# Causal row maxima: diagonal blocks of four query tiles in one masked group, the blocks ahead of the diagonal in groups without a mask

## What was changed

Per pair of heads there is now one group (`w == DIAGONAL`) that holds the four diagonal blocks of the four query tiles side by side in a bank. It has 8 score matmuls of 128 columns, and a mask of 8 matmuls whose moving operand is repeated over the four blocks (512, 384, 256 and 128 columns for each head). The three other groups of a pair hold query tile w + 1 against the keys ahead of its diagonal block, (w + 1) x 128 of them, with no mask. The columns of scores, of masks and of reductions per pair are as many as before.

The two partial maxima of query tiles 1 to 3 are joined by a new small VectorE operation per unit (`whole_maxima`), and the join waits for it. The order of pairs and tiles over the 8 groups is another, and so is the order of the heads in the first four score tiles. The places of groups among score tiles stay.

```diff
-TILE_ORDER = (0, 3, 2, 1)
-GROUP_PAIRS = (1, 0, 1, 1, 0, 1, 0, 0)
-GROUP_TILES = tuple(TILE_ORDER[GROUP_PAIRS[:g].count(GROUP_PAIRS[g])] for g in range(GROUPS))
+GROUP_PAIRS = (1, 0, 0, 1, 0, 1, 0, 1)
+GROUP_TILES = (0, 3, 0, 3, 1, 2, 2, 1)
+MASK_BLOCKS = tuple(range(P // HROWS))
+DIAGONAL = 3
...
+def row_products(core, u, g, banks):
...
+    blocks = [(i, i * P, (i + 1) * P, i * P) for i in range(NTB)] if w == DIAGONAL else [(w + 1, 0, (w + 1) * P, 0)]
+    for i, lo, hi, at in blocks:
         for k in range(2):
             j = 2 * pair + k
+            last = nc.tensor.matmul(banks[:, k, at:at + hi - lo], core.q_stack[head_rows(j), c, b * S + i * P:b * S + (i + 1) * P],
+                                    core.k_stack[head_rows(j), c, b * S + lo:b * S + hi], start=(at == 0),
+                                    stop=(w != DIAGONAL), tile_position=(HROWS * j, 0), skip_group_check=True)
...
+def row_mask(core, g, banks, blocks=MASK_BLOCKS):
...
+    for r in blocks:
+        for k in range(2):
+            j = 2 * pair + k
+            upper = core.row_masks[head_rows(j), 1, r, HROWS * r:P]
+            last = nc.tensor.matmul(banks[:, k, :].rearrange("p (i n) -> p i n", n=P)[:, :, HROWS * r:P],
+                                    core.row_masks[head_rows(j), 0, r, :],
+                                    upper.unsqueeze(1).to_broadcast([HROWS, NTB, P - HROWS * r]), start=False,
+                                    stop=(r == MASK_BLOCKS[-1]), tile_position=(HROWS * j, 0), skip_group_check=True)
...
+def whole_maxima(core, u):
+
+    place = core.minus_max[:, u % 2, 1:NTB, ONE_ROW:P:HROWS]
+    return core.nc.vector.tensor_tensor(place, place, core.ahead_max[:, u % 2, :, :], ALU.min)
...
+    HEADS = (2, 0, 1, 3, 0, 1, 2, 3, 0, 1, 2, 3)
...
             def turn_maxima(u):
-                pe.wait_ge(*max_ready.at(GROUPS * u))
+                pe.wait_ge(*maxima_whole.at(u))
...
+                    if groups and quarter == 2:
+                        dve.wait_ge(*max_ready.at(GROUPS * (u + 1)))
+                        whole_maxima(core, u + 1).then_inc(*maxima_whole.up(1))
```

More of the change, by code:

```diff
@@ L1002 @@
 GROUPS = 2 * NTB
-TILE_ORDER = (0, 3, 2, 1)
-GROUP_PAIRS = (1, 0, 1, 1, 0, 1, 0, 0)
-GROUP_TILES = tuple(TILE_ORDER[GROUP_PAIRS[:g].count(GROUP_PAIRS[g])] for g in range(GROUPS))
+GROUP_PAIRS = (1, 0, 0, 1, 0, 1, 0, 1)
+GROUP_TILES = (0, 3, 0, 3, 1, 2, 2, 1)
+MASK_BLOCKS = tuple(range(P // HROWS))
+DIAGONAL = 3
 def head_rows(j):
     return slice(HROWS * j, HROWS * (j + 1))
-def row_scores(core, u, g, banks):
+def row_products(core, u, g, banks):
     nc = core.nc
[L1018 to L1024, removed]
+    b, c, pair, w = u // NC, u % NC, GROUP_PAIRS[g], GROUP_TILES[g]
+    blocks = [(i, i * P, (i + 1) * P, i * P) for i in range(NTB)] if w == DIAGONAL else [(w + 1, 0, (w + 1) * P, 0)]
+    for i, lo, hi, at in blocks:
@@ L1025, in row_scores @@
         for k in range(2):
             j = 2 * pair + k
-            last = nc.tensor.matmul(banks[:, k, i * P + HROWS * r:(i + 1) * P], core.row_masks[head_rows(j), 0, r, :],
-                                    core.row_masks[head_rows(j), 1, r, HROWS * r:P], start=False,
-                                    stop=(r == P // HROWS - 1), tile_position=(HROWS * j, 0))
-    return last
+            last = nc.tensor.matmul(banks[:, k, at:at + hi - lo], core.q_stack[head_rows(j), c, b * S + i * P:b * S + (i + 1) * P],
+                                    core.k_stack[head_rows(j), c, b * S + lo:b * S + hi], start=(at == 0),
+                                    stop=(w != DIAGONAL), tile_position=(HROWS * j, 0), skip_group_check=True)
@@ new lines, in row_products @@
+    return last
+def row_mask(core, g, banks, blocks=MASK_BLOCKS):
+    nc = core.nc
+    pair = GROUP_PAIRS[g]
+    for r in blocks:
[6 more added lines that the diff above has]
+                                    stop=(r == MASK_BLOCKS[-1]), tile_position=(HROWS * j, 0), skip_group_check=True)
+    return last
@@ L1033, in row_maxima, with row_scores @@
+def row_scores(core, u, g, banks):
+    last = row_products(core, u, g, banks)
+    return row_mask(core, g, banks) if GROUP_TILES[g] == DIAGONAL else last
 def row_maxima(core, u, g, banks):
-    pair, i = GROUP_PAIRS[g], GROUP_TILES[g]
+    pair, w = GROUP_PAIRS[g], GROUP_TILES[g]
     first = ONE_ROW + 2 * pair * HROWS
-    return core.nc.vector.tensor_reduce(core.minus_max[:, u % 2, i, first:first + HROWS + 1:HROWS],
-                                        banks[:, :, 0:(i + 1) * P], AX.X, ALU.max, negate=True)
+    if w == DIAGONAL:
+        return core.nc.vector.tensor_reduce(core.minus_max[:, u % 2, :, first:first + HROWS + 1:HROWS].rearrange("p i k -> p k i"),
+                                            banks.rearrange("p k (i n) -> p k i n", n=P), AX.X, ALU.max, negate=True)
+    return core.nc.vector.tensor_reduce(core.ahead_max[:, u % 2, w, 2 * pair:2 * pair + 2],
+                                        banks[:, :, 0:(w + 1) * P], AX.X, ALU.max, negate=True)
@@ L1054, in project_heads @@
     LENT = {2 * NC + 3: 4, 3 * NC + 2: 7}
-    with core.stage("project_heads", 12) as (block, (product, parts_ready, whole_ready, high_ready, low_ready, stacked, out_by_scalar,
-                                  out_by_vector, v_ready, v_out, rows_ready, max_ready, *_)):
+    with core.stage("project_heads", 13) as (block, (product, parts_ready, whole_ready, high_ready, low_ready, stacked, out_by_scalar,
+                                  out_by_vector, v_ready, v_out, rows_ready, max_ready, maxima_whole, *_)):
         def row_banks(g):
@@ L1076, in emptied @@
                 engine.wait_ge(*out_by_scalar.at(sum(not by_vector(m) for m in range(n + 1))))
-        heads = Heads(emptied, product, v_out, max_ready)
+        heads = Heads(emptied, product, v_out, max_ready, maxima_whole)
         @block.tensor
@@ L1208, in _, with __init__ @@
                         evacuate(dve, n)
+            dve.wait_ge(*max_ready.at(GROUPS))
+            whole_maxima(core, 0).then_inc(*maxima_whole.up(1))
     return heads
 class Heads:
-    def __init__(self, emptied, product, v_out, max_ready):
-        self.emptied, self.product, self.v_out, self.max_ready = emptied, product, v_out, max_ready
+    def __init__(self, emptied, product, v_out, max_ready, whole_ready):
+        self.emptied, self.product, self.v_out, self.max_ready, self.whole_ready = emptied, product, v_out, max_ready, whole_ready
     def unit_in(self, engine, u):
@@ L1225, in values_in, with first_whole_in @@
         engine.wait_ge(*self.v_out.at(B))
+    def first_whole_in(self, engine):
+        engine.wait_ge(*self.whole_ready.at(1))
     def first_maxima_in(self, engine, n=GROUPS):
@@ L1247, in self_attention @@
     VALUE_PARTS = ((0, 0, S // 2), (0, S // 2, S), (1, P, S), (3, 3 * P, S), (2, 2 * P, S))
+    PARTS_BEHIND = {(0, 0): (1,), (0, 1): (2,), (1, 0): (3,), (1, 1): (4,)}
     EARLY_GROUPS = 2
@@ L1256, in place_of_turn @@
         return 0 if u == 0 else (TILES + 1) * u - 2
-    with core.stage("self_attention", 16) as (block, (rows_ready, max_ready, max_turned, max_added, scores_ready, exp_ready, masked,
+    with core.stage("self_attention", 17) as (block, (rows_ready, max_ready, max_turned, max_added, scores_ready, exp_ready, masked,
                                   attended_raw, raw_out, raw_turned, rsum_ready, attended_ready,
-                                  kv_ready, spread, product, evacuated, *_)):
+                                  kv_ready, spread, product, evacuated, maxima_whole, *_)):
         if fold is not None:
@@ L1314, in emptied, with rows @@
                     pe.wait_ge(*exp_ready.at(before - min((before + 1) // (TILES + 1), UNITS - 1)))
-            def maxima(u, g):
+            def rows(u, g):
                 n = group(u, g)
@@ L1326, in maxima, with mask @@
                     pe.wait_ge(*max_ready.at(n - 1))
-                row_scores(core, u, g, row_banks(n)).then_inc(*rows_ready.up(1))
+                last = row_products(core, u, g, row_banks(n))
+                if GROUP_TILES[g] != DIAGONAL:
+                    last.then_inc(*rows_ready.up(1))
+            def mask(u, g, blocks=MASK_BLOCKS):
+                if GROUP_TILES[g] != DIAGONAL:
+                    return
+                last = row_mask(core, g, row_banks(group(u, g)), blocks)
+                if blocks[-1] == MASK_BLOCKS[-1]:
+                    last.then_inc(*rows_ready.up(1))
+            def maxima(u, g):
+                rows(u, g)
+                mask(u, g)
             def join_maxima(u):
@@ L1345, in scores @@
             def scores(u, k):
-                b, c, j = u // NC, u % NC, k % HPC
+                b, c, j = u // NC, u % NC, HEADS[k]
                 n = u * TILES + k
@@ L1377, in _ @@
             maxima(1, 0)
-            heads.first_maxima_in(pe)
+            heads.first_whole_in(pe)
             heads.values_in(pe)
@@ L1391, in _ @@
                             turn_maxima(u + 1)
```

(18 more changed lines are left out.)

## What the kernel has to compute

```python
scores = jnp.einsum('bqhd,bkhd->bhqk', q, k) / np.sqrt(hd).astype(np.float32)
causal = jnp.tril(jnp.ones((s, s), bool))
scores = jnp.where(causal, scores, jnp.finfo(scores.dtype).min)
attn = jax.nn.softmax(scores, axis=-1)
o = jnp.einsum('bhqk,bkhd->bqhd', attn, v).reshape(b, s, d)
```

## The kernel as it stood

| | before |
|---|---|
| median time | 1421.69 us |
| profiled execution | 1421.64 us |
| its span | 1419.9 us |
| PE busy | 1302.7 us (92%) |
| DVE busy | 894.0 us (63%) |
| ACT busy | 719.5 us (51%) |
| POOL busy | 173.7 us (12%) |
| row maxima, DVE (320 reductions) | 252.5 us |
| exponentials, ACT (480) | 232.1 us |
| mask matmuls, PE (2560) | 97.7 us |
| group score matmuls, PE (640) | 98.5 us |

### Profiler output for the unedited kernel

How to read it: one execution, slowest core, us unless ns; L and a number is a source line. 1 busy time by engine, 2 the same in 40 slices (tenths; PEclk the granted TensorE clock), 3 DMA queues, 4 the chain that set the end, 5 groups by cost and what they waited for, 6 DMA issues and landing times. The chain is left out here.

```text
span 1419.9 us, 27146 instructions
## 1 busy us (share of the span) xinstructions
PE 1302.7 (92%) x10821; PEld 798.2 (56%) x10823; DVE 894.0 (63%) x2232; ACT 719.5 (51%) x1572; POOL 173.7 (12%) x223
## 2 busy tenths in 40 slices
PE   5799898889999989998899899999889999998998
PEld 5445464556544555455544554556337777776776
DVE  4668476754578666776577747864654777775343
ACT  1468433222258655775478446854343666664121
POOL 1203110200003220322023201321000000000000
PEclk9999799999999999999999999999996999999999
DMA  3200000200000000000000000001103000000000
GB/s 121 80 11 3 1 1 1 89 22 0 1 23 3 2 21 1 24 2 1 21 24 3 1 22 24 3 1 48 62 0 122 1 1 1 1 1 1 1 1 15
DMA packets 5452, 26.98 MB, mean 19 GB/s; under 512 B 656, under 2 KB 3024, under 8 KB 4560
## 3 DMA queue, kind: packets, MB, share of 16 engines
q1 hardware_dynamic: 5328, 25.26, 4.9%
HBM read 24.73 MB, written 0.52 MB: 18 GB/s over the span
## 5 line engine op out<-in xcount | busy, mean ns | idle before, releaser
L1037 DVE TENSOR_REDUCE minus_max<-ps 128x2 f16<-128x1024 f32 (+2 forms) x320 | 252.5, 826 | 70.9 <-PE ps L1027 70.6
L1461 ACT ACTIVATE scratch<-ps 128x512 f32<-128x512 f32 (+1 forms) x480 | 232.1, 536 | 67.8 <-PE ps L1356 61.8
L1435 POOL TENSOR_SCALAR_AFFINE_SELECT scratch<-scratch 128x512 f32<-128x512 f32 x160 | 100.5, 640 | 561.1 <-ACT scratch L1461 561.1
L1356 PE MATMUL ps<-stacks 32*128 32x512 f16 (+3 forms) x640 | 143.3, 304 | 0.0
L1720 PEld LDWEIGHTS ps<-weights,hidden 128*128 128x128 f32 x1088 | 127.0, 192 | 16.7 <-issue 16.7
L1370 PE MATMUL ps<-scratch,stacks 128*32 128x256 f32 (+2 forms) x1600 | 127.9, 400 | 5.3 <-DVE hidden L1293 5.3
L1720 PE MATMUL ps<-weights,hidden 128*128 128x128 f32 x1088 | 127.1, 275 | 0.0
L1021 PE MATMUL ps<-stacks 32*128 32x128 f16 (+3 forms) x640 | 98.5, 305 | 5.0 <-DVE scratch L1182 4.1
L1356 PEld LDWEIGHTS ps<-stacks 32*128 32x128 f16 x640 | 45.0, 92 | 101.9 <-ACT scratch L1461 48.7
L1799 DVE TENSOR_TENSOR hidden<-hidden,ps 128x512 f32<-128x512 f32 x72 | 49.3, 687 | 79.4 <-ACT hidden L1766 79.1
L1027 PEld LDWEIGHTS ps<-row_masks 32*128 32x128 bf16 x2560 | 90.1, 93 | 16.0
(11 more groups left out here) (322 smaller groups left out, 2369.4 us busy)
## 6 DMA issues: line engine op xcount, KB each, us to landing
weights<-in_l3f SPq DMA_DIRECT2D x1, 4184.0 KB, 13.3
weights<-in_l1f SPq DMA_DIRECT2D x1, 3076.0 KB, 10.4
weights<-in_l2b SPq DMA_DIRECT2D x4, 768.5 KB, 4.2
weights<-in_l2a SPq DMA_DIRECT2D x4, 707.5 KB, 4.1
weights<-in_l0f SPq DMA_DIRECT2D x1, 2756.0 KB, 9.1
weights<-in_l3x SPq DMA_DIRECT2D x1, 2126.0 KB, 7.8
weights<-in_l0x SPq DMA_DIRECT2D x1, 2114.0 KB, 10.7
weights<-in_l2f SPq DMA_DIRECT2D x1, 1616.5 KB, 7.0
```

Source lines behind the costliest of these rows:

```text
L1037: return core.nc.vector.tensor_reduce(core.minus_max[:, u % 2, i, first:first + HROWS + 1:HROWS], banks[:, :, 0:(i + 1) * P], AX.X, ALU.ma ...
L1356: last = nc.tensor.matmul(ring_bank(place_of_tile(n))[:, col:col + w], core.k_stack[head_rows(j), c, b * S + kt * P:b * S + (kt + 1) * P], ...
L1435: nc.gpsimd.affine_select(diagonal, diagonal, pattern=[[0, HPC], [1, P]], compare_op=ALU.is_ge, fill=0.0, base=0, channel_multiplier=-1).t ...
L1461: nc.scalar.activation(core.head_probs[:, (u % 2) * HPC + k % HPC, at:at + w], ring_bank(place_of_tile(n))[:, 0:w], ACT.Exp, scale=float(H ...
```

## Expected

No engine was taken as full; the self-attention unit's loop from join to join set the time. 0.2 to 0.6 us more a unit, likeliest 0.4, over 35 units is 14 us, plus 1 us behind projections: 1437 us, range 1410 to 1449.

## On the chip

Slower: a run takes 1.8% more time than it did.

The changed kernel takes 1446.05 us (median of 4 runs, 1444.72 to 1449.59) against 1421.02 us before: a ratio of 1.0179, 95% interval 1.0161 to 1.0197, or 25 us more. The profiled execution of after took 1449.59 us, the longest of the four.

A forecast was written before the change was run, and what follows sets the result against it.

The forecast's parts named there:

- no engine is full in a unit: Self-attention units, repeating from join to join every 7.88 us: no engine is full, the unit is a loop.
- columns stay equal and the work shrinks nowhere: Self-attention units: columns stay equal, so TensorE and VectorE save no work.
- the first diagonal group delays the values and the next unit's first tile: Behind the join, between score tiles 10 and 11: values and next unit's first tile start about 0.4 us later.
- a wait of 0.41 us for ScalarE: TensorE's wait at the first diagonal group's place, said to absorb part of the delay of about 0.4 us.
- the second diagonal group holds up tile 2 and its own reduction: The unit's other diagonal group, 0.78 us in one piece, holds up score tile 2 and its own reduction.
- groups without a mask hide less of the score tile beside them: Maskless groups in each unit are shorter but hide less of the score tile beside them; no size given.
- the small operation costs 0.2 us a unit: VectorE, straight on the way to the join: the small operation with its wait costs 0.2 us a unit.
- 1 us in all behind the projections: Joins behind the projections: 1 us added to the forecast for them.
- The sum, 0.4 us a unit over 35 units plus 1 us: 7 units in each of 5 stages: 35 x 0.4 = 14 us, plus 1 us behind projections, giving 1437 us.
- The rival: Six of eight groups land earlier, VectorE's mask waits mostly go: half a microsecond less a unit, 1404 us; faster 0.23.

The follow-up runs named there:

- the regrouped kernel: Changed kernel with the old order of groups and heads and no small VectorE operation, so only the grouping differs from the kernel before: 1438.69 us, ratio 1.0133.

## Afterwards

### Why the prediction was right in its direction, and where its steps failed

The main cause of the 25 us is the place of the mask columns. A unit has 1280 mask columns for each of its 4 heads, two heads side by side: 2 x 1280 at 0.44 ns a column are 1.1 us of TensorE, an estimate from matmuls of 512 and 128 columns (382 and 214 ns). Behind eight groups they lengthened a unit by 0.52 us, as taking them out of the kernel before showed (7.88 to 7.36); in its timeline score tiles of other heads run beside them. Behind two diagonal groups they lengthen it by 1.03 us, as taking them out of the regrouped kernel showed (8.44 to 7.41): nearly all is exposed. With the order of groups and heads as before and without the small VectorE operation that joins the partial maxima, so that only the grouping differed from before, the kernel took 1438.69 us, 17 us above before; with the masks left out of both, the two groupings lay 3.8 us apart (1401.47 and 1397.64 us). So some 13 of the 17 us come with the masks, and at most 3.8 with the grouping itself. The other 8 us are the small operation: the change without it took 1438.11 us.

Point by point:

- That the time rises, to 1437 us in a range of 1410 to 1449: right in direction; it was 1446, near the upper end, by 25 us where 15 were forecast.
- That no engine is full in a unit: this step is doubtful for TensorE. Its matmuls cover 62.48 of 64 us of a stage of the kernel before (416 to 480 us), and mask columns alone, taken out, shortened a unit by 0.52 us.
- That columns stay equal and the work shrinks nowhere: right. No matmul or reduction got slower, and 1438 fewer matmuls bought nothing.
- That the first diagonal group delays the values and the next unit's first tile by about 0.4 us, partly absorbed by a wait of 0.41 us for ScalarE: this step failed. The delay is 0.57 us, and nothing is absorbed. The 0.4 us set the new group's 512 + 1280 columns against the widest masked group of before, 512 + 320; the group that stood at that place was the narrowest, 128 + 320 columns, and 1344 more columns at 0.44 ns are 0.59 us. As for the wait, the values behind the group last until the first tile can start: it starts 0.57 us after them before (601.21 to 601.78) and after (605.89 to 606.46), with the same 0.41 us of idle weight loads each time. The releaser named there came last among semaphores, but what TensorE did in the meantime was to stream the values.
- That the second diagonal group holds up tile 2 and its own reduction: half right. The reduction waits (0.78 us) and what follows is later by another 0.24 us. Tile 2 costs nothing: it starts beside the masks (607.60), and though its semaphore rises only at 608.35, 0.03 us behind that of the last mask, ScalarE is just then through with the Exp before it (608.37).
- That groups without a mask hide less of the score tile beside them: right, and now with a size. Those stretches won 0.15, 0.15 and 0.13 us, not enough against 0.57 and 0.24.
- That the small operation costs 0.2 us a unit, and 1 us in all behind the projections: the sum came out by luck (8 us by 35 x 0.2 + 1, 7.9 measured), the places were not right. In a steady unit it costs 0.12, as the join would otherwise wait for an Exp; behind each of four layers' projections 0.8, 3.1 us in all, as it stands there behind an evacuation of 0.74 us in VectorE's order.
- The sum, 0.4 us a unit over 35 units plus 1 us: mis-sized. A steady unit grew by 0.55, the first two of a layer's stage by 0.81 and 0.54, so 20.8 us in place of 14; the projections lost 4.6 in place of 1.
- The rival, 1404 us because six of eight groups land earlier: it did not come about. Counted from the join, the unit's last four groups, none with a mask now, are complete 0.55, 0.44, 0.31 and 0.20 us later than before (by the semaphores of the two traces), since the two diagonal groups stand ahead of them. VectorE's waits in a unit are 0.80 and 0.78 us, where they were 0.21, 0.60 and 0.36.

That the order of groups and heads matters little is shown without the small operation alone: 1438.69 us in the order of before, 1438.11 in the new. With the operation the change in the order of before took 1529 to 1559 us. There the granted clock fell to 0.50 for whole stretches (453.5 to 538.9 us, and others) and the operation took 0.67 us at the end of 19 of 40 units; what share each has was not isolated.

### What to carry to other kernels

Where TensorE runs small matmuls of several heads side by side, count a stretch by its longest chain of one head's rows, not by the sum of columns, and against what stood at that very place before: here this gives, as an estimate at 0.44 ns a column, 0.59, 0.25, -0.14, -0.14 and -0.03 us for five stretches that changed by 0.57, 0.24, -0.15, -0.15 and -0.13. Mask columns spread over stretches that a long tile already fills were half free here (0.52 of 1.1 us a unit), and the same columns gathered in two of them were paid nearly in full (1.03). The 1438 matmuls saved bought nothing, as columns set the time. An operation put between the last reduction and the instruction that waits for it is priced by what else that instruction would have waited for, and by what stands ahead of it on its engine, place by place: 0.12 us in a steady unit, 0.8 behind a projection.

### What the runs showed of the hardware

The trace can show a matmul starting ahead of earlier ones of other rows, but its end is signalled in order. In program order the 8 masks of the first diagonal group stand ahead of score tile 11; in the trace of after the tile (head 3) starts at 605.27, and six of the masks (heads 0 and 1) only from 605.47 on. The tile's 0.28 us are over at 605.55, yet its semaphore rises at 606.01, 0.03 us behind that of the last mask (605.98), and its Exp starts at 606.04. The Trainium skill, "TensorE: Matmul & The Clock Gate", Part 3, The mechanism, says that matmuls start and end strictly in program order, while weight loads can be pulled ahead. For the ends these semaphores agree; the starts on record are in another order for different rows of the array. So the tile's Exp had to wait for the masks all the same.

A VectorE operation with two inputs in SBUF took 0.67 us where a GpSimd instruction of 0.63 us had started 0.02 us ahead of it, 0.37 us where one had started 0.33 us ahead, and 0.21 us where it started first; in the first two it ends 0.06 us behind GpSimd's instruction. The Trainium skill, "SBUF — State Buffer", section Who interferes with whom, says that such an operation contends with a GpSimd instruction that reads SBUF, that the ports they share are an exclusive lock, and that the order of issue decides who is blocked. The first two agree with that. That GpSimd is held up in its turn isn't seen: it took 0.64 us where the operation had started 0.09 us ahead of it.

The granted clock can fall to 0.50, the 1.2 GHz level, by a change of order alone: the change with the groups and heads in the order of before had it (mean clock 0.898 to 0.924 in four executions), and neither the same without the small operation (0.983) nor the change in its own order (0.980). One fall came at 453.5 us, and from 452 to 453 us TensorE had been busy for 0.22 us. What brought it about was not isolated.
